# The first dense product of a two-layer graph kernel: its weights and the first row tiles of x in smaller transfers

### What is the reference?

```python
hidden = x @ W0 + b                              # the first dense product: 4096x256 by 256x256
A = (adj != 0)
deg = sum(A, axis=0)
x1 = layernorm(x + A @ hidden / deg[:, None])
mx = x1 @ W1                                     # the second dense product, then scaled per row
sums = adj @ [gamma * scaled(mx), gamma - 1, 1]  # with norms, tanh and artanh per row
out = layernorm(x1 + mapped(relu(sums)))
```

### What was edited?

The weights of the first dense product are loaded in two transfers, one for each half of the contraction, each with a semaphore of its own; tile 0 waits on each half just before the contraction step that reads it. The first transfer of x, which held row tiles 0 and 1, becomes two, one for each tile, and tile 1 gets a wait of its own. The transfer of row tiles 2 and 3 and all later transfers keep their order.

```diff
-        w0_landed = sem("w0_landed")
-        first_landed = sem("first_landed")
+        w0_landed = [sem(f"w0_landed{k}") for k in range(KT)]
+        first_landed = [sem(f"first_landed{c}") for c in range(2)]
...
-            sp.dma_start(xT[:, 0, 0:2, :, :], x_cols[0, :, 0:2, :, :]).then_inc(first_landed, 16)
+            for c in range(2):
+                sp.dma_start(xT[:, 0, c, :, :], x_cols[0, :, c, :, :]).then_inc(first_landed[c], 16)
             sp.dma_start(xT[:, 0, 2:C, :, :], x_cols[0, :, 2:C, :, :]).then_inc(xT_landed[0], 16)
...
-            act.dma_start(w0_sb[:, :, :], w0).then_inc(w0_landed, 16)
+            for k in range(KT):
+                act.dma_start(w0_sb[:, k, :], w0[:, k, :]).then_inc(w0_landed[k], 16)
...
-                if t == 0:
-                    pe.wait_ge(first_landed, 16)
+                if t < 2:
+                    pe.wait_ge(first_landed[t], 16)
...
                 for k in range(KT):
+                    if t == 0:
+                        pe.wait_ge(w0_landed[k], 16)
                     last = pe.matmul(banks[:, t % BANKS, 0:F], xT[:, q, c, k, :], w0_sb[:, k, :],
...
             pe.wait_ge(const_ready, 2)
-            pe.wait_ge(w0_landed, 16)
             for t in range(T):
                 hidden(t)
```

### What does the profiler show before the change?

The page is one execution under the profiler, slowest core; times in us unless marked ns, Lnnn a source line. Parts: engine busy times, 40 slices in busy tenths (PEclk is TensorE's granted clock), DMA queues, the critical chain, the costliest instruction groups (busy, mean ns, idle before and its releaser), DMA issues.

```text
span 556.5 us, 9456 instructions
## 1 busy us (share of the span) xinstructions
PE 541.9 (97%) x3406; PEld 492.8 (89%) x3406; DVE 358.3 (64%) x1442; ACT 358.0 (64%) x417; POOL 121.2 (22%) x136
## 2 busy tenths in 40 slices
PE   8999999999999999999999999999999999999990
PEld 7888888888888888888889999999999999999990
DVE  2898789776977776699778850056205564376676
ACT  3655656565656555577777684586557767597761
POOL 4740202020202010123397530031003020021111
PEclk9999999999999999999999999999999999999996
DMA  7979889989999987400015577769787787868780
GB/s 300 402 266 383 319 331 392 324 318 357 372 385 404 378 317 287 180 2 0 1 57 183 216 281 279 278 226 332 274 296 265 252 300 263 293 236 297 256 324 19
DMA packets 22863, 148.07 MB, mean 266 GB/s; under 512 B 2464, under 2 KB 3104, under 8 KB 6432
## 3 DMA queue, kind: packets, MB, share of 16 engines
q1 hardware_dynamic: 22528, 147.07, 71.3%
q10 hardware_dynamic: 288, 0.39, 0.3%
HBM read 143.26 MB, written 4.19 MB: 265 GB/s over the span
## 4 chain that ended last, share of the span: by engine, by line
PE 95%; DVE 2%; DMA 1%; POOL 1%; issue 0%; ACT 0%; POOLq 0%; SPq 0%; ACTq 0%; DVEq 0%
PE banks L451 42%; PE banks L476 16%; PE banks L478 15%; PE banks L534 5%; PE banks L497 5%; PE banks L498 5%; PE banks L433 5%; PE banks L524 1%; DMA wide<-in_x_cols_dram 1%; PE banks L514 1%; PE banks L511 1%; POOL feats L246 1%; ACT L281 0%; POOL mx_norm L232 0%; DVE nodes L916 0%
## 5 line engine op out<-in xcount | busy, mean ns | idle before, releaser
L451 PE MATMUL banks<-feats,ring 128*128 128x512 f32 x1024 | 241.4, 393 | 0.0
L451 PEld LDWEIGHTS banks<-feats,ring 128*128 128x128 f32 x1024 | 191.2, 188 | 38.7
L611 DVE TENSOR_SCALAR_CACHE_REDUCE marks<-raw 128x512 uint8<-128x512 f32 x256 | 160.4, 682 | 42.9 <-DMA raw<-in_adj_cols_dram 30.0
L476 PE MATMUL banks<-feats,ring 128*128 128x260 f32 x768 | 182.7, 284 | 0.3 <-DVE feats L745 0.3
L478 PE MATMUL banks<-feats,ring 128*128 128x256 f32 x768 | 182.0, 279 | 0.0
L303 ACT ACTIVATE ring<-marks 128x2048 fp32r<-128x2048 uint8 x64 | 122.6, 1916 | 79.5 <-PE banks L451 77.8
L303 ACT ACTIVATE ring<-raw 128x2048 fp32r<-128x2048 f32 x64 | 121.4, 1909 | 59.0 <-PE banks L478 52.4
L478 PEld LDWEIGHTS banks<-feats,ring 128*128 128x128 f32 x768 | 145.8, 190 | 0.1
L476 PEld LDWEIGHTS banks<-feats,ring 128*128 128x128 f32 x768 | 144.2, 188 | 0.8 <-issue 0.8
L805 DVE SCALAR_TENSOR_TENSOR x1T_sb<-wide 128x256 f32<-128x256 f32 x32 | 13.5, 422 | 76.4 <-ACT wide L359 76.0
L497 PE MATMUL banks<-feats,ring 128*128 128x260 f32 x224 | 53.1, 283 | 0.0
(11 more groups left out here) (146 smaller groups left out, 454.0 us busy)
## 6 DMA issues: line engine op xcount, KB each, us to landing
raw<-in_adj_cols_dram SPq DMA_DIRECT2D x112, 1024.0 KB, 5.8
raw<-in_adj_tail_dram SPq DMA_DIRECT2D x16, 1024.0 KB, 6.2
wide<-in_x_dram SPq DMA_DIRECT2D x4, 1024.0 KB, 8.0
wide<-in_x_cols_dram SPq DMA_DIRECT2D x7, 512.0 KB, 12.3
out_dram<-nodes SPq DMA_DIRECT2D x7, 512.0 KB, 9.1
wide<-in_x_cols_dram SPq DMA_DIRECT2D x2, 256.0 KB, 4.9
w_sb<-in_w_dram ACTq DMA_DIRECT2D x1, 256.0 KB, 3.9
w_sb<-in_w_dram SPq DMA_DIRECT2D x1, 256.0 KB, 8.6
```

Of the source, the lines that this page charges most:

```text
L451: last = pe.matmul(acc[:, i, :].rearrange("p (s f) -> p s f", s=2), ring[:, n % RING, c, i * P:(i + 1) * P], both[:, :, C * q + c, :], sta ...
L476: pe.matmul(acc[:, i, 0:G], columns, low[:, t, 0:G], start=(t == 0), stop=False)
L611: last = dve.tensor_scalar(marks[:, n % BYTES, c, :], raw[:, n % RAW, c, :], 0.0, None, ALU.not_equal, ALU.add, accum_out=deg_parts[:, C * ...
```

### How fast was the old version?

| what | before |
|---|---|
| median of three runs (lowest to highest) | 558.37 us (558.02 to 558.45) |
| the profiled execution, its own time | 558.3 us |
| span of its trace | 556.5 us |
| TensorE matmul busy in the span | 541.9 us (97%) |
| VectorE / ScalarE busy | 358.3 / 358.0 us |
| chain that ended last: TensorE / DMA | 95% / 1% |
| median from issue to landing: weights / 256 KB of x | 3.9 / 4.9 us |
| TensorE busy, 0 to 8 us | 6.27 us, granted clock 1.00 |

### Did it help?

About level: a run takes 0.26% more time than it did.

| | before | after |
|---|---|---|
| median of 12 runs (lowest to highest) | 558.21 us (558.02 to 558.51) | 559.71 us (558.08 to 562.1) |
| ratio, 95% interval | | 1.0026 (1.0017 to 1.0036) |
| the profiled execution, its span | 558.3 us, 556.5 us | 559.73 us, 557.8 us |
| TensorE's wait for the second piece of x | 0.36 us | 1.34 us |

The kernel became 0.26% slower, 1.50 us between the medians. Its times also spread: 4.0 us from the fastest to the slowest run, against 0.5 us before.

The account below looks back on a forecast made before the run. The prediction took the landing of x's second piece to bound the start and move the end; half of a 0.4 us later issue, plus 0.2 us, gave 558.6 us, no change that counts, range 557.9 to 559.2 us.

Parts of the forecast that it names:

- the arrival of x, not of the weights, bounds the start: First 8 us: TensorE waits 0.20 us for the weights, then 0.36 us for x's second piece; starting tile 0 earlier gains nothing.
- the end moves by as much as the landing of the second piece: Chain that ended last: second piece issued at 1.16 us, 6.03 us of transfer, then TensorE without a break to the end.
- the later issue costs up to 0.4 us, taken at half, plus 0.2 us,: One more SyncE issue ahead of the second piece: tile 2 starts some 0.4 us later or hardly moves; half taken.
- the most there was to gain was about 0.56 us: Start of the kernel: both waits gone if the second piece came early too, 0.20 + 0.36 = 0.56 us, or 557.8 us.
- The way named for a slower end: Before tile 2 and the next whole group: TensorE waits twice, 0.4 then about 0.8 us, about 559.6 us; chance of slower 0.05.

### Why was the prediction wrong?

The measured outcome first: the kernel is 0.26% slower (558.21 to 559.71 us, ratio 1.0026, 1.0017 to 1.0036) because the second piece of x, row tiles 2 and 3, lands 1.40 us later in the profile (8.59 against 7.19 us): 0.47 us of that is its later issue, 0.93 us a longer transfer. It lands so late because the bias, 128 reads of one and the same 1 KB row, is issued at the same moment (1.63 and 1.64 us) and holds it up. With 128 different rows in place of the copies of that one, and nothing else changed, the piece landed in 4.0 us in place of 6.96 us and the kernel took 558.08 us (ratio 0.9998, 0.9989 to 1.0007). The two transfers met in the kernel before too (1.16 and 1.15 us); why the meeting costs more half a microsecond later is open.

- **That the arrival of x, not of the weights, bounds the start** was right. Tile 0 began 0.41 us earlier (4.32 against 4.73 us), and that only lengthened the wait before tile 2, from 0.36 to 1.34 us. With the weights split alone the wait before tile 2 went too, and still the kernel took 558.21 us, ratio 1.0001; its first four matmul records took 1.9 us in place of 0.9 us at the later pace.
- **That the end moves by as much as the landing of the second piece** was right for a later landing. Landing and first chunk product both moved by 1.40 us, and the span by 1.3 us. In six variants that took back or moved parts of the change, the first chunk product's shift came back in the span to within 0.4 us. An earlier landing does not count in full: with the weights split alone the piece landed 2.2 us earlier (4.98 us), and the first chunk product came 0.09 us earlier.
- **That the later issue costs up to 0.4 us, taken at half, plus 0.2 us,** is the step that failed. The issue did move by 0.47 us, but the transfer also lengthened by 0.93 us, from 6.03 to 6.96 us, a term that the sum did not have at all: it knew of a landing that follows its issue or stays, and the bias stood in no term of it. Either split alone keeps that small: split weights alone leave the piece ahead of the bias (3.8 us of transfer), split x alone puts it behind a bias issued 0.46 us earlier (5.85 us, and 558.38 us, ratio 1.0005, 0.9997 to 1.0014). Only both together move both by one issue, so that they meet again, later. The two halves do not add up: ratios of 1.0001 and 1.0005 apart, 1.0026 together.
- **That the most there was to gain was about 0.56 us** held as far as was tried. With one bias row left and both splits kept, TensorE did not wait for x, and the kernel took 557.85 us against 558.23 us, which is within the uncertainty (ratio 0.9994, 0.9985 to 1.0003). The first chunk product came 0.40 us earlier there, and 0.59 us earlier with 128 different rows, a little more than was thought possible.
- **The way named for a slower end**, halved packets and later issues that also hold up the next group of four tiles, gave a time near the measured one (559.6 us) for a reason that does not hold: TensorE waited once, not twice, and with the same halved packets and the same issue places the second piece took 3.87 us when the bias came later.

What was missed could be read from the profile of before: the two first pieces of x are 256 KB each and were issued 0.44 us apart, yet one took 3.7 us and the other 6.03 us, and the DMA engines moved 96 GB/s from 5 to 6 us. The 6.03 us were taken as the price of such a transfer, where some 2 us of them were the collision: an estimate from the 3.87 and 4.0 us that the piece took without the copies beside it. The range stood on a landing that moves at most with its issue, and it ended at 559.2 us.

Three things stay open. Why the transfer met by the bias takes 6.03 us in one order and 6.96 us in the other, in one profile each, was not settled; the changed kernel's runs, 558.08 to 562.1 us, say that the delay differs from run to run, from none to over twice that of the profile. The Trainium skill, DMA: Bandwidth & Descriptors, in the section on why a DMA increments its semaphore by 16 and not by 1, says that a transfer runs on up to 16 engines that finish independently. The trace agrees: of the 16 semaphore steps that tell of the second piece's landing in the changed kernel 14 came by 6.94 us, the last two at 8.39 and 8.59 us; in the kernel before 15 came by 6.19 us, the last at 7.19 us. The wait is thus for the slowest of the 16; which engines those are was not followed further. And whether the memory or the engine's reading side is what makes copies of one row slow was not tried.

### What carries over to other kernels?

When two transfers of the same size, issued within half a microsecond, take 3.7 and 6.0 us, find what the slow one meets before costing a change of their order: moving an issue by one place can part two transfers or bring them together again. A small broadcast load by many reads of one row was a bad neighbour here for a load that TensorE waits on. With the urgent load issued 0.49 us ahead of it, that load took 3.8 us; but look at the broadcast's own landing too, since issued late it holds up its own reader (here TensorE, by way of VectorE, 1.36 us). Splitting a load so that work can start earlier can pay only if the next load is on time too; here, even where it was, the gain was within the measurement's uncertainty.

### What did the runs show of the hardware?

128 reads of one 1 KB row took 6.2 us to land in the kernel before, 7.9 us in the changed one, and 5.3 to 7.4 us in the three variants that split or ordered the transfers otherwise; 128 different rows of 1 KB took 4.2 us in the changed kernel's order. The packets themselves were slower: in the kernel before, the 128 packets of the bias took 87 ns on average and up to 218 ns; with different rows, the last 128 packets of 1 KB on ScalarE's queue took 46 ns each. While the copies were in flight the core's DMA engines together moved 96 GB/s (before) and 108 GB/s (changed) from 5 to 6 us, and 341 GB/s with different rows. Issued at 5.51 us, after the weights and the first tiles of x had landed, the copies took 7.21 us to land, but 3.6 us of these passed before their first packet, at 9.14 us; then the rate fell again, from 393 GB/s (9 to 10 us) to 229 GB/s (10 to 11 us). ScalarE's and SyncE's transfers were issued on two queues, and still one slowed the other. The Trainium skill, DMA: Bandwidth & Descriptors, section Queues, rings and completion order, says that these two queues are rings on the same 16 engines; the trace fits that: the second piece took 6.96 us with the bias beside it and 3.87 us without. Sharing alone is not what cost the time, for with 128 KB of different rows beside it the piece took 4.0 us.

The first float32 products ran slowly, with a granted clock of 1.00 throughout: in the kernel before, a matmul record of the first dense product took up to 637 ns against a median of 379 ns, and in the changed kernel the first six records began about 0.43 us apart, the later ones 0.22 us apart. Where TensorE then waited for the second piece of x, as in these two, that cost nothing; with the weights split alone the 128 records took 29.00 us where the later pace gives 27.9 us. A wait for the second half of the weights is part of it; what else slows them was not tried.
